# Adjacency loads of a graph network kernel moved to ScalarE's queue, and filler products on TensorE at both ends

## What was changed

From batch 2 on `adj` comes as one load of 1 MB, issued by ScalarE at a place in its own list (`load_adj_of`), where SyncE issued four of 256 KB. ScalarE waits there for the mask and the complement of batch b-2. The first two weights get a semaphore of their own, and `scale_w` waits for these two alone. TensorE's list gets small products whose results nobody reads (`keep_warm`): 29 in the first batches and 45 in the last. The order of the other steps is as before on every engine.

```diff
-        s_weights, s_wscaled = sem("s_weights"), sem("s_wscaled")
+        s_weights1, s_weights, s_wscaled = sem("s_weights1"), sem("s_weights"), sem("s_wscaled")
...
-            load_x(2); load_x(3); load_adj(2, 0); load_adj(2, 1); load_adj(2, 2); load_adj(2, 3); load_adj(3, 0)
...
+            load_x(2); load_x(3); load_x(4); load_x(5); transpose_of(0, 0); transpose_of(0, 1)
+            transpose_of(0, 2); load_x(6); transpose_of(0, 3); transpose_of(1, 0); transpose_of(1, 1)
...
-            for dst, src in ((w_root1_sb, w_root1), (w_rel1_sb, w_rel1[RELATION]),
-                             (w_root2_sb, w_root2), (w_rel2_sb, w_rel2[RELATION])):
+            for dst, src in ((w_root1_sb, w_root1), (w_rel1_sb, w_rel1[RELATION])):
+                act.dma_start(dst[:], src).then_inc(s_weights1, 16)
+            for dst, src in ((w_root2_sb, w_root2), (w_rel2_sb, w_rel2[RELATION])):
                 act.dma_start(dst[:], src).then_inc(s_weights, 16)
...
+            def load_adj_of(b):
+                act.wait_ge(s_mask, b - 1)
+                act.wait_ge(s_unmask[1], b - 1)
+                act.dma_start(adj_in[b % 2][:], adj_tiles[b]).then_inc(s_adj[b % 2], 16)
...
+            unmask_of(1, 0); load_adj_of(2); unmask_of(1, 1); e1T_of(0); inv_deg_bc_of(1); unmask_of(2, 0)
+            load_adj_of(3); unmask_of(2, 1); y1_hi_of(0); hT_of(1); unmask_of(3, 0); load_adj_of(4); h_hi_of(2)
+            e1T_of(1); unmask_of(3, 1); e2_of(0); inv_deg_bc_of(2); hT_of(2); load_adj_of(5); y1_hi_of(1)
...
-                dve.wait_ge(s_weights, WEIGHTS * 16)
+                dve.wait_ge(s_weights1, 32)
                 nc.vector.tensor_scalar(w_root1_sb[:], w_root1_sb[:], 1.0 / H_SCALE, None, ALU.mult)
...
-            def keep_warm(products):
+            def keep_warm(products, bank=value_ps[0]):
                 for _ in range(products):
-                    nc.tensor.matmul(value_ps[0][:, 0:P], ident[:], ident[:], start=True, stop=True)
+                    nc.tensor.matmul(bank[:, 0:P], ident[:], ident[:], start=True, stop=True)
...
+            zT_of(0); degrees_of(0); keep_warm(4); inv_deg_bc_of(0, (s_degmax, 1)); keep_warm(3)
+            agg1_of(0, (s_invbc, 1)); root1_of(0, (s_hT, 1)); keep_warm(19); degrees_of(1, (s_agg1T, 1))
+            rel1_of(0); inv_deg_bc_of(1, (s_degmax, 2)); keep_warm(3); agg1_of(1, (s_invbc, 2)); y1_of(0)
...
+            h3T_of(14, (s_h3Tlo, 14), (s_g3Tlo, 14)); keep_warm(3, gnn_c); value_of(13, 0); value_of(13, 1)
+            score_of(14, 0); score_of(14, 1); score_of(14, 2); score_of(14, 3); value_of(13, 2); value_of(13, 3)
+            keep_warm(9, gnn_c); h3T_of(15, (s_h3Tlo, 15), (s_g3Tlo, 15)); keep_warm(10, gnn_c); score_of(15, 0)
+            score_of(15, 1); score_of(15, 2); score_of(15, 3); value_of(14, 0); value_of(14, 1)
+            keep_warm(12, gnn_c); value_of(14, 2); value_of(14, 3); value_of(15, 0); value_of(15, 1)
+            keep_warm(11, gnn_c); value_of(15, 2); value_of(15, 3)
```

More of the change, by code:

```diff
@@ L15 @@
 KINDS = 4
-WEIGHTS = 5 + KINDS
+WEIGHTS = 3 + KINDS
 VCOLS = DIM + 2
@@ L277, in _ @@
-            transpose_of(6, 3); load_adj(12, 2); load_adj(12, 3); transpose_of(7, 0); transpose_of(7, 1)
-            transpose_of(7, 2); transpose_of(7, 3); load_x(13); load_adj(13, 0); load_adj(13, 1)
-            load_adj(13, 2); load_adj(13, 3); transpose_of(8, 0); store(6); transpose_of(8, 1)
-            transpose_of(8, 2); transpose_of(8, 3); load_x(14); transpose_of(9, 0); store(7); transpose_of(9, 1)
-            load_adj(14, 0); load_adj(14, 1); load_adj(14, 2); load_adj(14, 3); transpose_of(9, 2)
@@ L282, in _ @@
[L282 to L286, removed]
@@ L287, in _ @@
-            transpose_of(13, 3); transpose_of(14, 0); transpose_of(14, 1); transpose_of(14, 2)
-            transpose_of(14, 3); store(12); store(13); transpose_of(15, 0); transpose_of(15, 1)
-            transpose_of(15, 2); transpose_of(15, 3); store(14); store(15)
+            load_x(2); load_x(3); load_x(4); load_x(5); transpose_of(0, 0); transpose_of(0, 1)
+            transpose_of(0, 2); load_x(6); transpose_of(0, 3); transpose_of(1, 0); transpose_of(1, 1)
+            transpose_of(1, 2); load_x(7); transpose_of(1, 3); transpose_of(2, 0); transpose_of(2, 1); store(0)
@@ new lines, in _ @@
+            store(1); transpose_of(2, 2); load_x(8); transpose_of(2, 3); transpose_of(3, 0); transpose_of(3, 1)
+            load_x(9); transpose_of(3, 2); transpose_of(3, 3); transpose_of(4, 0); transpose_of(4, 1); store(2)
+            transpose_of(4, 2); store(3); load_x(10); transpose_of(4, 3); transpose_of(5, 0); transpose_of(5, 1)
+            transpose_of(5, 2); load_x(11); store(4); transpose_of(5, 3); transpose_of(6, 0); transpose_of(6, 1)
+            transpose_of(6, 2); store(5); load_x(12); transpose_of(6, 3); transpose_of(7, 0); transpose_of(7, 1)
@@ new lines, in _ @@
+            transpose_of(7, 2); transpose_of(7, 3); load_x(13); transpose_of(8, 0); store(6); transpose_of(8, 1)
+            transpose_of(8, 2); transpose_of(8, 3); load_x(14); transpose_of(9, 0); store(7); transpose_of(9, 1)
+            transpose_of(9, 2); transpose_of(9, 3); load_x(15); transpose_of(10, 0); store(8)
+            transpose_of(10, 1); transpose_of(10, 2); transpose_of(10, 3); transpose_of(11, 0); store(9)
+            transpose_of(11, 1); transpose_of(11, 2); transpose_of(11, 3); store(10); transpose_of(12, 0)
@@ L291, in _ @@
+            transpose_of(12, 1); transpose_of(12, 2); transpose_of(12, 3); store(11); transpose_of(13, 0)
+            transpose_of(13, 1); transpose_of(13, 2); transpose_of(13, 3); transpose_of(14, 0)
+            transpose_of(14, 1); transpose_of(14, 2); transpose_of(14, 3); store(12); store(13)
+            transpose_of(15, 0); transpose_of(15, 1); transpose_of(15, 2); transpose_of(15, 3); store(14)
+            store(15)
             for i in range(2):
@@ L431, in unmask_of @@
                 tiles = slice(half * TILES // 2, (half + 1) * TILES // 2)
-                act.wait_ge(s_adj[b % 2], TILES * arrivals(b, 2))
+                act.wait_ge(s_adj[b % 2], 16 * (TILES + b // 2))
                 if b >= 4:
@@ new lines, in _ @@
+            load_adj_of(3); unmask_of(2, 1); y1_hi_of(0); hT_of(1); unmask_of(3, 0); load_adj_of(4); h_hi_of(2)
+            e1T_of(1); unmask_of(3, 1); e2_of(0); inv_deg_bc_of(2); hT_of(2); load_adj_of(5); y1_hi_of(1)
+            h_hi_of(3); h3_hi_of(0); inv_deg_bc_of(3); e1T_of(2); g3T_hi_of(0); h3T_hi_of(0); e2_of(1)
+            t4_of(0, 0); hT_of(3); t4_of(0, 1); h_hi_of(4); y1_hi_of(2); exp_of(0, 0); exp_of(0, 1); t4_of(0, 2)
+            t4_of(0, 3); h3_hi_of(1); e1T_of(3); unmask_of(4, 0); exp_of(0, 2); g3T_hi_of(1); h3T_hi_of(1)
@@ new lines, in _ @@
+            unmask_of(4, 1); e2_of(2); exp_of(0, 3); t4_of(1, 0); load_adj_of(6); inv_deg_bc_of(4); t4_of(1, 1)
+            exp_of(1, 0); y1_hi_of(3); hT_of(4); t4_of(1, 2); exp_of(1, 1); t4_of(1, 3); h_hi_of(5); h3_hi_of(2)
+            unmask_of(5, 0); exp_of(1, 2); g3T_hi_of(2); h3T_hi_of(2); e1T_of(4); unmask_of(5, 1); e2_of(3)
+            t4_of(2, 0); exp_of(1, 3); load_adj_of(7); t4_of(2, 1); inv_deg_bc_of(5); unmask_of(6, 0)
+            t4_of(2, 2); y1_hi_of(4); exp_of(2, 0); hT_of(5); t4_of(2, 3); h_hi_of(6); h3_hi_of(3); exp_of(2, 1)
@@ L523, in _ @@
+            h3T_hi_of(3); g3T_hi_of(3); e1T_of(5); exp_of(2, 2); e2_of(4); unmask_of(6, 1); exp_of(2, 3)
+            y1_hi_of(5); inv_deg_bc_of(6); load_adj_of(8); t4_of(3, 0); t4_of(3, 1); h_hi_of(7); hT_of(6)
+            t4_of(3, 2); exp_of(3, 0); exp_of(3, 1); t4_of(3, 3); h3_hi_of(4); unmask_of(7, 0); g3T_hi_of(4)
+            h3T_hi_of(4); unmask_of(7, 1); e1T_of(6); e2_of(5); t4_of(4, 0); load_adj_of(9); exp_of(3, 2)
             exp_of(3, 3); inv_deg_bc_of(7); t4_of(4, 1); t4_of(4, 2); y1_hi_of(6); unmask_of(8, 0); h_hi_of(8)
@@ L525, in _ @@
             exp_of(4, 2); e2_of(6); e1T_of(7); unmask_of(8, 1); t4_of(5, 0); inv_deg_bc_of(8); exp_of(4, 3)
[L526 to L539, removed]
@@ L540, in _ @@
-            unmask_of(13, 1); y1_hi_of(12); t4_of(10, 2); h3_hi_of(11); t4_of(10, 3); exp_of(10, 0)
-            exp_of(10, 1); g3T_hi_of(11); h3T_hi_of(11); h_hi_of(14); e1T_of(13); e2_of(12); t4_of(11, 0)
-            exp_of(10, 2); exp_of(10, 3); inv_deg_bc_of(14); t4_of(11, 1); unmask_of(14, 0); y1_hi_of(13)
-            hT_of(14); t4_of(11, 2); exp_of(11, 0); h_hi_of(15); t4_of(11, 3); h3_hi_of(12); exp_of(11, 1)
-            e1T_of(14); g3T_hi_of(12); h3T_hi_of(12); exp_of(11, 2); e2_of(13); exp_of(11, 3); t4_of(12, 0)
@@ L545, in _ @@
-            hT_of(15); unmask_of(15, 0); inv_deg_bc_of(15); exp_of(12, 0); y1_hi_of(14); t4_of(12, 1)
-            t4_of(12, 2); t4_of(12, 3); exp_of(12, 1); exp_of(12, 2); e1T_of(15); h3_hi_of(13); e2_of(14)
-            g3T_hi_of(13); h3T_hi_of(13); exp_of(12, 3); unmask_of(14, 1); y1_hi_of(15); t4_of(13, 0)
-            t4_of(13, 1); exp_of(13, 0); exp_of(13, 1); t4_of(13, 2); t4_of(13, 3); h3_hi_of(14); e2_of(15)
```

(63 more changed lines are left out.)

## What the kernel has to compute

```python
h = relu(layernorm(x))
m = (adj == 1)                                   # per graph 512 x 512
deg = max(m.sum(axis=1), 1)
def conv(x, w_rel, w_root, b):
    agg = einsum('bij,bid->bjd', m, x) / deg
    return x @ w_root + b + agg @ w_rel[1]
x = x + elu(conv(elu(conv(h, w_rel1, w_root1, b1)), w_rel2, w_root2, b2))
h = relu(layernorm(x))
e = leaky_relu(einsum('bid,bjd->bij', h * a_0, h), 0.2)
x = x + einsum('bij,bjd->bid', softmax(where(m, e, -9e15)), h)
```

## The kernel as it stood

| | |
|---|---|
| timed runs | 317.76, 319.31, 319.39 us; median 319.31 |
| profiled execution | 318.33 us, of which 316.5 us is the span in the trace |
| busy | TensorE 280.4 us (89%), VectorE 262.3 (83%), ScalarE 230.5 (73%), GpSimd 168.5 (53%) |
| mean granted TensorE clock | 0.956 of full speed |
| chain that ended last | TensorE 51%, DMA 13%, VectorE 10%, issue 8%, ScalarE 6%, GpSimd 6%, SyncE's queue 4% |
| issue to landing, median | `adj_in` 3.5 us (64 loads of 256 KB), `probT` 3.2 us (64 transposes) |
| SyncE waiting ahead of an `adj` load | 19.2 us for ScalarE's complement, 3.8 us for VectorE's mask |

### One profiled run, no edit

How to read it: one execution, slowest core, us unless ns; L and a number is a source line. 1 busy time by engine, 2 the same in 40 slices (tenths; PEclk the granted TensorE clock), 3 DMA queues, 4 the chain that set the end, 5 groups by cost and what they waited for, 6 DMA issues and landing times.

```text
span 316.5 us, 7454 instructions
## 1 busy us (share of the span) xinstructions
PE 280.4 (89%) x2234; PEld 209.2 (66%) x2234; DVE 262.3 (83%) x870; ACT 230.5 (73%) x403; POOL 168.5 (53%) x263
## 2 busy tenths in 40 slices
PE   8398989899999899999599999999999998784943
PEld 8245665768777678668377877777777868562633
DVE  4676899998998799989459988989989888997672
ACT  2447547979888798979457797898688976687740
POOL 2037117386868657868428665587867472431000
PEclk9759999999999999999879999999999999999697
DMA  7955401576669294875954546559373644525754
GB/s 208 288 183 161 157 3 36 99 201 128 174 86 262 55 243 84 228 139 133 177 141 93 134 86 186 101 114 245 110 166 76 128 100 68 120 45 103 124 107 106
DMA packets 95037, 42.72 MB, mean 135 GB/s; under 512 B 69906, under 2 KB 86804, under 8 KB 94996
## 3 DMA queue, kind: packets, MB, share of 16 engines
q1 hardware_dynamic: 93696, 41.96, 57.5%
q10 hardware_dynamic: 1300, 0.27, 0.5%
HBM read 21.24 MB, written 4.19 MB: 80 GB/s over the span
## 4 chain that ended last, share of the span: by engine, by line
PE 51%; DMA 13%; DVE 10%; issue 8%; ACT 6%; POOL 6%; SPq 4%; ACTq 1%; DVEq 0%; POOLq 0%
DMA probT<-prob_parts 10%; PE gnn_b L964 8%; PE gnn_a L964 6%; PE gnn_c L1003 3%; PE value_ps L1083 3%; PE value_ps L1088 3%; PE value_ps L1085 3%; PE gnn_c L1014 3%; PE score_ps L1068 3%; POOL prob_parts L361 3%; PE gnn_b L1042 3%; PE gnn_b L1040 3%; PE score_ps L1074 2%; PE score_ps L1070 2%; PE score_ps L1063 2%
## 5 line engine op out<-in xcount | busy, mean ns | idle before, releaser
L361 POOL TENSOR_TENSOR prob_parts<-prob,prob_parts 128x512 f16<-128x512 f32 x56 | 65.3, 1167 | 63.4 <-ACT prob_parts L505 62.9
L505 ACT ACTIVATE prob_parts<-score,exp_bias 128x512 f16<-128x512 f32 x64 | 45.8, 715 | 9.2 <-DMA probT<-prob_parts 9.1
L1083 PE MATMUL value_ps<-h_hi,probT 128*128 128x130 f16 x256 | 37.1, 224 | 14.4 <-DMA probT<-prob_parts 11.8
L499 ACT ACTIVATE prob<-score,exp_bias 128x512 f32<-128x512 f32 x64 | 46.0, 719 | 3.3 <-DVE exp_bias L796 3.3
L786 DVE CUSTOM_DVE_ANT_0 score<-score_ps,t 128x512 f32<-128x512 f32 x64 | 43.0, 681 | 2.9 <-ACT t L491 2.7
L491 ACT ACTIVATE t<-score_ps 128x512 f32<-128x512 f32 x64 | 37.1, 595 | 8.2 <-PE score_ps L1074 5.5
L1068 PE MATMUL score_ps<-h3T_hi,g3T_hi 128*128 128x512 f32 x64 | 38.5, 602 | 2.2 <-DVE h3T_lo L764 2.2
L1083 PEld LDWEIGHTS value_ps<-h_hi,probT 128*128 128x128 f16 x256 | 24.7, 99 | 21.4 <-DMA probT<-prob_parts 13.5
L1085 PE MATMUL value_ps<-h_lo,probT 128*128 128x130 f16 x256 | 37.0, 223 | 0.0
L435 ACT ACTIVATE unmask<-adj_in 128x1024 bf16<-128x1024 int32 x32 | 33.7, 1053 | 0.5 <-PE score_ps L1074 0.4
L329 POOL TENSOR_SCALAR z<-x_in,neg_mean,rstd 128x128 f32<-128x128 f32 x56 | 29.2, 535 | 1.0 <-POOL rstd L319 0.8
(11 more groups left out here) (106 smaller groups left out, 744.1 us busy)
## 6 DMA issues: line engine op xcount, KB each, us to landing
adj_in<-in_adj SPq DMA_DIRECT2D x64, 256.0 KB, 3.5
x_in<-in_x SPq DMA_DIRECT2D x16, 256.0 KB, 3.3
out<-y_out SPq DMA_DIRECT2D x16, 256.0 KB, 2.8
probT<-prob_parts SPq DMA_TRANSPOSE x64, 3.2
w_root_sb<-in_L_gnn_w_root ACTq DMA_DIRECT2D x2, 64.0 KB, 3.2
w_rel_sb<-in_L_gnn_w_rel ACTq DMA_DIRECT2D x2, 64.0 KB, 4.2
a_cols<-in_L_gnn_a ACTq DMA_DIRECT2D x4, 0.5 KB, 6.3
b_rows<-in_L_gnn_b ACTq DMA_DIRECT2D x2, 0.5 KB
```

The source lines that it names most:

```text
L361: nc.gpsimd.tensor_tensor(prob_parts[t % 2][:, NODES:2 * NODES], prob[t % 2][:], prob_parts[t % 2][:, 0:NODES], ALU.subtract).then_inc(s_p ...
L499: nc.scalar.activation(prob[t % 2][:], score[n % 3][:], ACT.Exp, scale=-1.0, bias=exp_bias[b % 2][:, t:t + 1]).then_inc(s_prob, 1)
L505: nc.scalar.activation(prob_parts[t % 2][:, 0:NODES], score[n % 3][:], ACT.Exp, scale=-1.0, bias=exp_bias[b % 2][:, t:t + 1]).then_inc(s_p ...
L1083: nc.tensor.matmul(value_ps[t % 2][:, 0:VCOLS], probT[t][:, j, :], h3_hi[b % 2][:, j, :], start=(j == 0), stop=False)
```

## A guess before measuring

The prediction took TensorE to set the pace in the long middle (busy 77.11 of 80 us). From 319.3 us it took 2.5 for the middle, 2 for the start and 2 for the end: 312.8 us, range 306.5 to 319.0.

## Measured

Change in run time: +1.7%.

The changed kernel takes 324.55 us (median; 321.39 to 326.04) beside 318.53 us for the kernel before on the same chips: ratio 1.0172, with a 95% interval of 1.0107 to 1.0236. It is slower by 1.7%, where 2% faster was forecast. A kernel's time is here the median of all its runs, while its ratio counts only the runs in the faster of two states, so that the two can differ a little. The profiled execution has a span of 324.0 us (before 316.5).

A forecast was written before the change was run, and what follows sets the result against it.

The forecast's parts named there:

- The middle gives back 2.5 us: Long middle: adj loads in another queue take back about half of 4.6 us of transpose delay and some clock dip: 2.5 us.
- The start gains 2 us net: Start: first mask some 3 us earlier, warm clock 1.6 us and about as much after, fillers eat about 4; net 2 us.
- The end gains 2 us by the clock: End, 290 to 300 us: at full clock instead of 0.66, 7.79 busy us shrink by about 2 us; fillers fit the idle.
- The way to a slower kernel: All batches: ScalarE stands at its loads, 1 MB loads run beside transposes, exponentials and probT come later: about 326 us; slower 0.13.
- fourteen issues of half a microsecond: ScalarE, all batches: half a microsecond for each of 14 loads, making about 326 us in the slower case.

## Review

### Why the prediction was wrong

The main cause of the slowdown is where ScalarE's list places its loads of 1 MB. With nothing but the loads moved, the kernel took 324.02 us, 1.3% more than before; with the loads put back on SyncE and the rest of the change kept, 320.2 us, the same as before. At those places the loads run beside transposes that TensorE and ScalarE wait for, and a transpose so caught lands only behind the load: eleven took over 4.5 us, up to 8.75 where the median is 3.2, all eleven beside a load, while the 44 that met no load took at most 3.7. Cut the span at about 64 and 290 us, where the convolutions of the third and of the last batch end. In this middle TensorE waited 11.6 us for transposes (7.4 before), ScalarE 12.7 (7.4 before) and VectorE's masks 3.2 us for the loads themselves (none before), and the clock fell behind the longest waits. With the same loads issued by the same engine right behind the complement that frees their buffer, the kernel took 313.54 us instead of 324.55; with the places kept and, from the seventh batch on, a quarter of the bytes, it took 310.63.

1. *The middle gives back 2.5 us, since in another queue the loads no longer hold up the transposes.* This is the step that failed. The middle became 8.7 us longer. A load in another queue still stands in a transpose's way: one issued at 64.47 us on ScalarE's queue landed at 72.0, and a transpose issued at 65.65 on SyncE's at 74.4, after 8.7 us. Before, in one queue, the same transpose, issued at 65.73 behind four loads of 256 KB, landed at 70.6, after 4.8 us; with the loads back in that queue and the rest of the change kept it took 7.8. The Trainium skill says on its page "DMA: Bandwidth & Descriptors", section "Issuing engines are not separate DMA queues", that DMAs of all issuers run on the same 16 DMA engines and interleave, and that a second issuer saves only issue time. The trace agrees on both points: the transpose was not spared (8.7 us), and SyncE's queue went from 4% to 1% of the chain that ended last. What mattered is when the load starts, and I did not look where each load stands in ScalarE's list against the exponentials whose result the next transpose takes. Not all of the 8.7 us goes with the loads: with them back on SyncE the middle was, in one execution, still 3.9 us longer than before, and the forecast had put an effect of the rest of the change on the middle at nothing.

2. *The start gains 2 us net: an earlier first mask and a warmer clock, less the time of the fillers.* The parts were right: the mask started 3.1 us earlier (8.68 against 11.77 us), the first aggregation took 1.97 us instead of 3.57, and the 19 fillers behind `root1` took 4.24 where about 4 were forecast. But the start did not get shorter (64.2 against 63.6 us): a term was missing. ScalarE's list holds the load of batch 2 until 17.08 us, and that of batch 3 until after its first step on batch 2, which waits for the load of batch 2; so loads at 22.56 and 27.72 us follow each other, each on landing of the one before, and the mask of batch 4 waited 2.11 us. With the loads issued earlier (the first at 11.67 us) the start was 1.9 us shorter than before.

3. *The end gains 2 us by the clock.* Right in the changed kernel: 1.7 us, at a granted clock of 1.00 in the stretch of the last scores where it was 0.66. In the six profiled executions with the fillers the end took 33.3 to 35.7 us, in the two without them 35.3 and 36.0.

4. *The way to a slower kernel: ScalarE stands at its loads, and loads of 1 MB beside the transposes make exponentials and `probT` late in all batches, 326 us.* That loads beside transposes make them late was right, for eleven of 64. ScalarE standing at its loads was not it: with a quarter of the bytes at the same places the time was 2.6% below the kernel before. The time was near (324.55 us) by luck: it was the sum of fourteen issues of half a microsecond, and the loss lies in the waits of the middle. I gave 0.13 to slower; a transpose of 7.85 us right behind `adj` loads in the trace before was already the evidence that loads delay transposes, and I read it as a matter of queue order.

What stays open: why, with the loads back on SyncE and the rest of the change kept, the time was that of before (ratio 0.9997, 0.9937 to 1.0057). In its profiled execution start and end were 1.1 us shorter together and the middle 3.9 longer, with ten transposes over 4.5 us where before there were eight. That an earlier start shifts the loads against the transposes is only argued. How much of the loss in the middle is late transposes and how much late masks is not separated; nor is how much of the transposes' delay is shared engines and how much shared memory. Loads of 1 MB at the early places on SyncE's queue, and four loads of 256 KB from ScalarE, were not tried, so no run here tells the queue from the place where the early loads gain over the kernel before.

### What to carry to other kernels

A large load can hold up a short transfer that runs beside it, in the same queue or another, so place it where no short transfer that others wait for runs beside it. Here a load stood up to 3.0 us behind the last reader of its buffer from the seventh batch on, and 2.8 to 5.5 us in the batches before; issuing each right behind that reader took the kernel from 324.55 to 313.54 us. It did not end the collisions: a transpose issued 0.3 us ahead of a load still took 7.7 us. Before moving a load, write down which transfers are issued just ahead of it and in the 5 to 8 us after it, and who waits for them. When a list of one engine both waits for a load and issues the next one, look whether the next could be issued ahead of that wait.

### What the runs showed of the hardware

- A transpose of 256 KB issued 1.2 us behind a load of 1 MB in another queue landed 2.4 us behind that load (8.7 us); behind a load of 256 KB, issued just as close, it took 3.6.
- In the changed kernel 11 of the 20 transposes that overlapped a load of 1 MB took over 4.5 us; of the 44 others none took over 3.7.
- A load of 1 MB took 5.0 to 5.4 us before the first transposes, and 5.1 to 7.6 with transposes under way (on ScalarE, in the changed kernel).
- TensorE was busy 1.74 of the 4 us from 70 to 74 us, at a granted clock of 1.00. The clock was then 0.97 from 74 to 76 us and 0.50 (1.2 GHz) from 76.26 to 78.2, where four products took 1.91 us instead of 1.09.
- The filler products ran at 0.22 us each at full clock (19 in 4.24 us), not the 0.33 that 20 took at the very start of the kernel before.
- ScalarE's load of batch 10 stands in its list behind two steps that started at 141.30 and 141.78 us, and it was issued at 141.01 (changed kernel): the issue did not wait for the work ahead of it to be done.
